# Routed experts: exact store counts for GpSimd, later block additions, four row buffers

## The edit

GpSimd's wait for stored tiles was one number per batch, the same for all three store buffers: the number of groups of three tiles begun. It becomes one number per batch and buffer, so that the wait is for exactly the tiles that the batch touches. The block additions (and the stores of finished batches behind them) stand two tiles later in the order, and `got` has four buffers instead of two.

```diff
-ADD_LAG = 3
+ADD_LAG = 5
+N_GOT = 4
...
-        need_g = sb("need_g", [1, NB, N_GROUPS])
-        need_s = sb("need_s", [1, NB])
-        need_u = sb("need_u", [1, NB], U32)
+        need_g = sb("need_g", [1, NB, NBUF, N_GROUPS])
+        need_s = sb("need_s", [1, NB, NBUF])
+        need_u = sb("need_u", [1, NB, NBUF], U32)
...
-        got = [sb(f"got{i}", [P, SUB, D]) for i in range(2)]
+        got = [sb(f"got{i}", [P, SUB, D]) for i in range(N_GOT)]
...
             def gather(b):
-                stored = pool.value_load(need_u[0:1, b:b + 1], min_val=16, max_val=N_GROUPS * 16)
                 for k in range(NBUF):
+                    stored = pool.value_load(need_u[0:1, b, k:k + 1], min_val=16, max_val=N_GROUPS * 16)
                     pool.wait_ge(s[f"stored{k}"], stored)
                     pool.nop(nofuse=True)
-                after(pool, "combined", b - 1, alone=True)
+                after(pool, "combined", b - N_GOT + 1, alone=True)
...
-            link(nc.vector.tensor_tensor(need_g[:], group_no[0:1, :].unsqueeze(1).to_broadcast([1, NB, N_GROUPS]),
-                                         until.unsqueeze(2).to_broadcast([1, NB, N_GROUPS]), ALU.is_lt))
+            link(nc.vector.tensor_tensor(need_g[:], ring_no[0:1].unsqueeze(1).to_broadcast([1, NB, NBUF, N_GROUPS]),
+                                         until.unsqueeze(2).unsqueeze(3).to_broadcast([1, NB, NBUF, N_GROUPS]), ALU.is_lt))
             link(nc.vector.tensor_reduce(need_s[:], need_g[:], AX_X, ALU.add))
-            nc.vector.tensor_scalar(need_u[:], need_s[:], 16.0, None, ALU.mult).then_inc(s["need_ready"], 1)
+            nc.vector.tensor_scalar(need_u[:], need_s[:], 16.0, 16.0, ALU.mult, ALU.max).then_inc(s["need_ready"], 1)
...
             def add(b):
 
-                after(dve, f"got1_{b % 2}", fills(b, 2) * (SUB * 16), alone=True)
-                after(dve, f"got0_{b % 2}", fills(b, 2) * (SUB * 16), alone=True)
-                nc.vector.tensor_tensor(batch(xres, b), batch(xres, b), got[b % 2][:], ALU.add
+                after(dve, f"got1_{b % N_GOT}", fills(b, N_GOT) * (SUB * 16), alone=True)
+                after(dve, f"got0_{b % N_GOT}", fills(b, N_GOT) * (SUB * 16), alone=True)
+                nc.vector.tensor_tensor(batch(xres, b), batch(xres, b), got[b % N_GOT][:], ALU.add
                                         ).then_inc(s["combined"], 1)
...
-        "group_no": rows(np.arange(N_GROUPS) * NBUF),
+        "ring_no": rows(np.arange(N_TILES).reshape(N_GROUPS, NBUF).T.reshape(-1)),
```

More of the change, by code:

```diff
@@ L66 @@
 TABLE = {"entry_e": E, "entry_from": 1, "entry_val": 2, "entry_no": 1, "entry_row": RE, "tile_no": N_TILES,
-         "group_no": N_GROUPS, "dump_row": N_TILES}
+         "ring_no": N_TILES, "dump_row": N_TILES}
 X_GROUPS = ((0, 1), (1, 2), (2, 4), (4, 8), (8, 12), (12, 16))
@@ L106, in build @@
         tile_no = part(table_sb, TABLE, "tile_no")
-        group_no = part(table_sb, TABLE, "group_no")
+        ring_no = part(table_sb, TABLE, "ring_no").rearrange("p (k g) -> p k g", k=NBUF)
         dump_row = part(table_sb, TABLE, "dump_row")
@@ L246, in build @@
             h_psum h_silu h_high h_low y_psum yT_saved yo_tr yo_ready stored0 stored1 stored2
-            clear_in got0_0 got0_1 got1_0 got1_1 combined out_in""".split()
+            clear_in got0_0 got0_1 got0_2 got0_3 got1_0 got1_1 got1_2 got1_3 combined out_in""".split()
         s = {n: sem(n) for n in names}
@@ L747, in gather @@
             def gather(b):
-                stored = pool.value_load(need_u[0:1, b:b + 1], min_val=16, max_val=N_GROUPS * 16)
                 for k in range(NBUF):
+                    stored = pool.value_load(need_u[0:1, b, k:k + 1], min_val=16, max_val=N_GROUPS * 16)
                     pool.wait_ge(s[f"stored{k}"], stored)
                     pool.nop(nofuse=True)
-                after(pool, "combined", b - 1, alone=True)
+                after(pool, "combined", b - N_GOT + 1, alone=True)
                 for j in range(SUB):
                     nc.gpsimd.indirect_dma_start(
-                        got[b % 2][:, j, :], None, rows_out,
-                        bass.IndirectOffsetOnAxis(ap=slots[:, b, 1, j:j + 1], axis=0)).then_inc(s[f"got1_{b % 2}"], 16)
+                        got[b % N_GOT][:, j, :], None, rows_out,
+                        bass.IndirectOffsetOnAxis(ap=slots[:, b, 1, j:j + 1], axis=0)).then_inc(s[f"got1_{b % N_GOT}"], 16)
                 for j in range(SUB):
@@ L760, in gather @@
                         bass.IndirectOffsetOnAxis(ap=slots[:, b, 0, j:j + 1], axis=0),
-                        compute_op=ALU.add).then_inc(s[f"got0_{b % 2}"], 16)
+                        compute_op=ALU.add).then_inc(s[f"got0_{b % N_GOT}"], 16)
             pool.wait_ge(s["need_ready"], 1)
```

## The computation

```python
gate_probs = softmax(einsum('bsh,eh->bse', x, gate_w))      # x after layernorm
top_v, top_i = lax.top_k(gate_probs, 2)
comb_w = einsum('bsk,bske->bse', top_v, one_hot(top_i, 8))
for e in range(8):
    h = silu(einsum('bsh,hf->bsf', x, w1[e]) + b1[e])       # f = 512
    y = einsum('bsf,fh->bsh', h, w2[e]) + b2[e]
    out = out + y * comb_w[..., e:e + 1]
# result: x before layernorm + out
```

## Baseline

| what | before |
|---|---|
| three runs, us | 631.61, 631.83, 628.36 (median 631.61) |
| profiled execution | 627.6, span 625.8 |
| busy: TensorE, VectorE, ScalarE, GpSimd | 85%, 74%, 47%, 60% |
| loads `got`, 64 of them | mean 1038 ns |
| loads that add to `xres`, 64 of them | mean 1647 ns |
| GpSimd idle before loads of `got`, until stores land | 85.7 us in 2 waits |
| VectorE idle before the block additions | 31.1 us in 4 waits |
| VectorE's last work on a tile starts at | 594.16 |
| TensorE, longest wait of the expert stage (at 485.23) | 4.06 us, then products of 630 ns, others 400 ns |
| DMA engines busy, 496 to 586 us | 97%, 305 GB/s |
| last block addition (VectorE) | 622.27 |

### Its profile

The page is one execution under the profiler, slowest core; times in us unless marked ns, Lnnn a source line. Parts: engine busy times, 40 slices in busy tenths (PEclk is TensorE's granted clock), DMA queues, the critical chain, the costliest instruction groups (busy, mean ns, idle before and its releaser), DMA issues.

```text
span 625.8 us, 10647 instructions
## 1 busy us (share of the span) xinstructions
PE 529.5 (85%) x2977; PEld 427.6 (68%) x2977; DVE 463.4 (74%) x1391; ACT 297.0 (47%) x658; POOL 374.1 (60%) x318
## 2 busy tenths in 40 slices
PE   3999999999999999995207999999997999999910
PEld 2687787777777877775205888887875888878700
DVE  6566988888878888876525878888886788889810
ACT  2434333333333333322203777776776577777710
POOL 3333277776667767776750000088858888888885
PEclk9999999999989999995557999999999899999965
DMA  8425777757665620111166676789998899999643
GB/s 297 130 67 176 280 287 289 288 205 274 258 258 225 259 96 33 33 38 45 50 253 226 222 256 240 268 266 298 303 286 253 242 295 318 310 303 312 184 94 63
DMA packets 66826, 134.21 MB, mean 214 GB/s; under 512 B 8144, under 2 KB 26704, under 8 KB 61648
## 3 DMA queue, kind: packets, MB, share of 16 engines
q1 hardware_dynamic: 51408, 116.22, 51.6%
q0 software_dynamic: 15360, 17.32, 12.3%
HBM read 29.82 MB, written 62.54 MB: 148 GB/s over the span
## 4 chain that ended last, share of the span: by engine, by line
PE 64%; DVE 9%; DMA 8%; issue 8%; POOL 6%; ACT 2%; SPq 1%; POOLq 0%; DVEq 0%; ACTq 0%
PE conv L418 5%; PE qp L482 4%; PE rows L413 4%; PE conv L420 4%; PE conv L419 4%; PE qp L418 4%; PE qp L481 4%; DMA wst<-wres 4%; PE qp L420 4%; PE qp L419 4%; PE kvp L418 3%; PE kvp L420 3%; PE kvp L419 3%; POOL xres L758 3%; PE kv L442 3%
## 5 line engine op out<-in xcount | busy, mean ns | idle before, releaser
L717 POOL DMA_INDIRECT rows_in<-yrow,slots x128 | 124.4, 972 | 53.5 <-issue 32.6
L754 POOL DMA_INDIRECT got<-rows_out,slots x64 | 66.4, 1038 | 104.7 <-DMA rows_out<-yo 85.7
L758 POOL DMA_INDIRECT xres<-rows_out,slots x64 | 105.4, 1647 | 19.5 <-issue 18.0
L1064 DVE TENSOR_TENSOR hl<-hf,hh 128x512 fp32r<-128x512 f32 x156 | 108.3, 694 | 5.4
L687 ACT ACTIVATE hf<-qp,wst 128x512 f32<-128x512 f32 x104 | 72.1, 693 | 46.1 <-PE qp L420 41.6
L1062 DVE CAST hh<-hf 128x512 fp32r<-128x512 f32 x156 | 70.6, 453 | 27.8 <-ACT hf L687 26.6
L612 ACT ACTIVATE yrow<-xres,nb,rs 128x128 f32<-128x128 f32 x64 | 26.4, 482 | 55.7 <-DVE nb L932 55.7
L418 PE MATMUL qp<-xT_h,wst 128*128 128x512 f32 x104 | 45.7, 440 | 1.6 <-DVE xT_l L1032 1.6
L739 POOL TENSOR_TENSOR rs<-ve,half 128x8 f32<-128x8 f32 x20 | 35.9, 1797 | 18.4 <-DVE ve L809 17.2
L687 ACT ACTIVATE hf<-kvp,wst 128x512 f32<-128x512 f32 x52 | 36.1, 694 | 21.5 <-PE kvp L420 19.9
L673 ACT ACTIVATE yo<-gate_wo,wv 128x128 f32<-128x128 f32 x156 | 44.2, 373 | 0.8 <-PE gate_wo L413 0.7
(11 more groups left out here) (182 smaller groups left out, 1488.8 us busy)
## 6 DMA issues: line engine op xcount, KB each, us to landing
wst<-wres SPq DMA_DIRECT2D x39, 1030.5 KB, 5.4
rows_out<-tail SPq DMA_DIRECT2D x28, 1280.0 KB
xg<-rows_in SPq DMA_DIRECT2D x39, 272.0 KB, 3.4
rows_out<-yo SPq DMA_DIRECT2D x39, 256.0 KB
wraw<-in_w_experts SPq DMA_DIRECT2D x8, 512.0 KB, 4.3
out_x<-xres SPq DMA_DIRECT2D x16, 256.0 KB, 3.6
rows_in<-tail SPq DMA_DIRECT2D x9, 272.0 KB, 2.1
rows_in<-yrow,slots POOLq DMA_INDIRECT x128, 4.0
```

Source lines behind the costliest of these rows:

```text
L717: nc.gpsimd.indirect_dma_start(rows_in, bass.IndirectOffsetOnAxis(ap=slots[:, f, k, j:j + 1], axis=0), rows_of(f)[:, j, :], None).then_inc ...
L754: nc.gpsimd.indirect_dma_start(got[b % 2][:, j, :], None, rows_out, bass.IndirectOffsetOnAxis(ap=slots[:, b, 1, j:j + 1], axis=0)).then_in ...
L758: nc.gpsimd.indirect_dma_start(xres[:, b * SUB + j, :], None, rows_out, bass.IndirectOffsetOnAxis(ap=slots[:, b, 0, j:j + 1], axis=0), com ...
L1064: nc.vector.tensor_tensor(hl[c][:], hf[c][:], hh[c][:].bitcast(F32), ALU.subtract).then_inc(s["h_low"], 1)
```

## Forecast, written ahead of the run

The end was taken as GpSimd's start plus sixteen batches plus its waits. Gains of 6.4 + 4.0 = 10.4 us, with about 1 us perhaps lost, made about 10 us off 631.6: 621.5 us, range 616 to 628.

## Measured

The edit saved 1.6% of the run time.

The changed kernel took 620.38 us (median of 10 runs, 615.71 to 625.59); the kernel before took 630.02 us in the 10 runs beside it. The ratio is 0.9837, with a 95% interval of 0.9803 to 0.9872, so 9.6 us are gone. The forecast was 621.5 us.

A forecast was written before the change was run, and what follows sets the result against it.

The forecast's parts named there:

- the forecast's first step: Expert stage: TensorE, nearly always busy, does not set the end; GpSimd's start, sixteen batches and its waits do.
- the first start: GpSimd's first load waits for the eighth store instead of nine, so it starts 6.4 us earlier, near 399.3.
- the wait before the fifth batch: GpSimd's 4.33 us wait for the eighteenth store vanishes, as batch 4 touches at most seventeen tiles; worth 4.0 us.
- the two terms of the forecast: GpSimd's earlier first load, 6.4 us, and its vanished wait before the fifth batch, 4.0 us, together 10.4 us.
- the finer count costs nothing: The wider count is made before VectorE's idle 14.12 us, where it costs nothing.
- The stalls of VectorE and TensorE: VectorE's 5.04 us before an addition and TensorE's 4.06 us go through later additions and four buffers; off the path.
- The other side: Earlier loads meet fuller DMA queues: batches take 0.6 us more, weight loads come late, TensorE drops to half clock; 632 us.

## Afterwards

### Why the prediction was right

Side by side, in us after the issue of the first store, with the measured times:

| kernel | first load | fifth batch | last load | measured |
|---|---|---|---|---|
| before | 56.75 | 114.78 | 269.77 | 630.02; 631.02 beside the experiments |
| changed | 48.47 | 103.25 | 258.78 | 620.38 |
| exact counts alone | 48.44 | 103.78 | 258.61 | 621.18 |
| later additions and four buffers alone | 54.31 | 113.06 | 269.11 | 628.6 |
| exact count for the first batch alone | 48.47 | 114.41 | 271.64 | 630.37 |
| exact counts for all batches but the first | 54.29 | 107.06 | 262.02 | 622.7 |

**The main cause.** The kernel's end is set by GpSimd, which issues the indexed loads of sixteen batches back to back, and the exact counts let it start its fifth batch 11.5 us earlier (103.25 instead of 114.78 us after the first store). From there to the last load it takes the same time in the changed kernel and before: 155.5 and 155.0 us. The 11.5 us are worked out from the trace as follows. The batch no longer waits for the eighteenth store but for the sixteenth, which is issued 13.1 us sooner; it also landed 0.3 us faster (3.43 instead of 3.75 us after its issue); and 1.9 us are given back, since the load starts 2.74 instead of 0.84 us after the landing, behind the reading of two more counts. (GpSimd had finished the loads before it just then, 0.08 us after the landing, so it wouldn't have been ready sooner.) With the exact counts alone the kernel took 621.18 us, practically the 620.38 us of the whole change; with the later additions and four buffers alone it took 628.6 us, a ratio of 0.9984 to the kernel before, whose interval includes 1.

**That GpSimd and not TensorE sets the end** was the forecast's first step, and it was right. With the later additions and four buffers alone, TensorE's long wait of 4.1 us was gone and its last work came 6 us sooner, counted from the first store; the time did not move.

**The size of the gain**, forecast as 10.4 us (6.4 from the first start, 4.0 from the wait before the fifth batch) and measured as 9.6, was right as a sum, and that is partly luck, since the terms were not what they seemed. In the pair of profiles the first load came 8.3 us earlier, the wait before the fifth batch shrank by only 1.7 and the four batches between took 1.6 us less, 11.5 us together. Nor do the two terms of the forecast add up: they are two limits on one start, that of the fifth batch. It comes when the four batches before it are issued and when its last store has landed and the counts are read, whichever is later. Moving only the first load earlier gave nothing (630.37 us), since the wait before the fifth batch grew from 4.33 to 13.63 us. With exact counts for all batches but the first, 8 us were gained (622.7 us). Of the whole change's further gain the measured times can't tell, since the intervals overlap (ratios 0.981 to 0.9931 and 0.9803 to 0.9872); in the profiles the fifth batch comes 3.8 us and the last load 3.2 us later than in the changed kernel.

**The wait before the fifth batch** was forecast to vanish. It did not: GpSimd was free at 454.81 us and started at 457.47, after 2.66 us. The step that failed is that the finer count costs nothing. The forecast priced making the counts on VectorE and left out reading them on GpSimd, three times a batch instead of once, each read followed by its wait. The sixteenth store had landed at 454.73, but the counts of the other two buffers were read only then, and GpSimd was past the last wait at 456.74. A read with its wait took 0.6 and 1.3 us here. It cost little: apart from the first load, where 0.6 us show, all other reads run under the loads before them and leave 0.30 us between batches, as with the exact counts alone, where the same two reads ended before the fourth batch's loads did.

**The first load** came 8.3 us earlier, not 6.4 (48.47 instead of 56.75 us after the first store). Stores are 6.4 us apart, as forecast; the other 1.9 us is how soon the load followed the store that releases it. In the profile of the kernel before it was 5.35 us after the issue of the ninth store, since that store landed late: fifteen of its sixteen increments had come after 2.04 us, the last only after 4.52. In two other kernels that wait for the same store it landed after 2.04 and 2.06 us, and the load came after 2.88 and 2.89. The changed kernel's eighth store landed after 2.03 us and the load came after 3.48, since one more count had to be read behind it, 0.6 us. So 2.5 us of the 8.3 are a late landing in the one profile before, which a forecast can't tell from a single profile. The kernel's time hardly hangs on it: with the later additions and four buffers alone the first load came 2.4 us sooner than before, the wait before the fifth batch was 6.18 instead of 4.33 us, and the change in time can't be told from none. The late landing is also most of why the kernel with exact counts for all batches but the first was expected at 625 to 627 us and took 622.7.

**The stalls of VectorE and TensorE** (5.04 and 4.06 us around 483 us) were forecast to go thanks to the later additions and the buffers. They went, but they also go without these: with the exact counts alone, TensorE's longest wait from 400 us on is 0.8 us. And they go with the later additions and four buffers alone, whose longest wait there is 0.9 us. Either half of the change is enough: the rows of the late fifth batch landed after VectorE had reached the fixed place of their addition, and it helps to bring the batch sooner or to put the place later. Four buffers removed a 2.90 us wait of GpSimd before the third batch (it stands in the profile with the exact counts alone), and the fifth batch stood 2.66 us instead: it came at 103.25 against 103.78 us.

**The other side**, fuller DMA queues that make each batch 0.6 us longer, did not happen: twelve batches take 155.5 instead of 155.0 us, 0.04 us each. The loads' issue time on GpSimd is the same, a median of 0.98 us for a load into the buffer and 1.58 us for one that adds (0.99 and 1.58 before), with 0.30 us between them. The DMA engines are 97% busy from 500 to 570 us, as before (98%), and TensorE's granted clock is 1.00 there in both profiles, the level of 2.4 GHz. The Trainium skill, "DMA: Bandwidth & Descriptors", section "SWDGE vs HWDGE vs iDMA", says that for transfers issued from GpSimd software on that engine computes the descriptors; the trace agrees in that the engine is occupied for each load, 0.98 us in the median. How that time depends on the fullness of the queues no run here shows, since they were as full before.

### What to carry to other kernels

When an engine works through a list back to back and waits a few times on another's progress, write the end as the latest of "this item is ready, plus all items behind it": the one item that binds decides, and a gain ahead of it is lost in its wait (630.37 us for an earlier first load alone). A wait rounded up to whole groups costs what the rounding holds back at the binding item, here two stores or 13.1 us, of which 11.5 were gained; then the next limit binds (3.8 us at the fifth batch, when only the first batch's wait stays rounded up). Where one wait becomes several, count what stands between them on the waiting engine: it is hidden while that engine still works on earlier items, and paid in full behind the wait that binds (1.9 us here). Reading the other buffers' counts before that wait would be the thing to try; no run here did. Before a stall is taken for a cause, ask what made the data late: here the stall of VectorE and TensorE vanished with the exact counts, with no later addition and no more buffers.

### What the runs showed of the hardware

The time from the issue of a 256 KB store to the start of the load that waits for it varied between 2.88 and 5.35 us for the same store, the ninth, in kernels that do the same work up to there. The difference is one of the store's sixteen semaphore increments, which came 2.5 us after the fifteenth. This isn't rare: in each of the six profiles, of the 30 to 36 stores whose sixteen increments are all recorded, 4 to 6 had their last one over 1 us behind. In the changed kernel's profile the landings of 13 of the 39 stores, those of one buffer, are shown: they took 2.0 us at least, 3.0 in the median and 4.4 at most. The Trainium skill, "DMA: Bandwidth & Descriptors", section "Anatomy of one DMA — SWDGE (gpsimd) path", gives about 2.0 us fixed plus bytes over 436 GB/s for transfers issued by GpSimd. By that, as an estimate, this size would take 2.6 us; these stores are issued by SyncE, and their median is 0.4 us above it.

A count read by GpSimd took 0.3 us in the median of 48 in the changed kernel, and 0.6 with what follows it up to the end of its wait; the second read before the fifth batch took 0.97 us, and 1.3 so counted.

The stretch before the first store of a tile ended between 348.63 and 356.09 us in six profiled executions. Both ends are of kernels that have the same code up to there, so it isn't the change; what it is, no run shows. That is more than half of the whole gain, so two spans alone would have misjudged it: they differ by 6.0 us, the measured medians by 9.6.
